# A transformer tower: running sum kept as centered features and their mean, turned back by a centering matmul

### What does this kernel compute?

```python
def _layernorm(x, axis=-1, eps=1e-05):
    m = jnp.mean(x, axis=axis, keepdims=True)
    v = jnp.var(x, axis=axis, keepdims=True)
    return (x - m) / jnp.sqrt(v + eps)

h = _L0_tok_ref(x, ...)                   # A: scale * cosine similarity * gate + bias
h = h + _L0_attn_ref(_layernorm(h), Q, E) # B: linear attention, 8 heads, causal mask
h = h + _L0_ffn_ref(_layernorm(h), ...)   # C: shared MLP + 2 of 4 experts
h = h + _L1_attn_ref(_layernorm(h), ...)  # D: window attention, windows of 64, 8 heads
h = h + _L1_ffn_ref(_layernorm(h), ...)   # E, F: y = x + 2 of 16 experts, layernorm(y) * gamma + beta
return h
```

### Which lines change?

`h_all` keeps 65 columns for a sequence in place of 64: the centered features and, in the last, the mean. The matmuls that turn a result multiply it by a 64x65 matrix (identity minus 1/64, and a column of 1/64) in place of a transposition by the identity, so that each result arrives centered with its mean beside it; the bias of the convolution is prepared in the same way once. `center` falls away for stages B to E, and their squares and scaled features are read from `h_all`. Only F, whose input is not kept, still centers. GpSimd adds features and mean separately to the output, one operation more. All five lists of `ORDER` are laid anew; the lists of PE and DVE are shown. The tiles `centered` and `total`, and their semaphores, stay for F alone.

```diff
 EPS = 1e-5
 BIG = 3.0e38
 TP = (TAPS + 1) // 2
+FM = F + 1
+HF = G * FM
 LC = L + 1
 
 
 SPLIT = {"conv": TP * 128}
 
-PLAIN = {"ident": 128, "causal": L, "band": L, "bias_conv": F, "alpha": 1, "tau": 1, "scale": 1,
+PLAIN = {"ident": 128, "causal": L, "band": L, "middle": 2 * FM, "bias_conv": FM, "alpha": 1, "tau": 1, "scale": 1,
          "q0": 2 * 128, "e0": NP0 * F,
          "gwc": E0, "w1c": 2 * 128, "w1s": F, "w2c": E0 * F, "w2s": 128, "w3c": 3 * F, "eb3": F, "gbc": E0, "rank_c": E0,
          "b1c": E0 + 1, "b2c": 3, "b3c": 1,
...
     "pe": (
-        "C.h1.1+4 E.in.4+6 D.flip.2+5 A.load.0+1 D.score.3+5 C.hs.0+4 D.mix.2+5 E.out.2+6 C.h2.0+4 C.h2.1+4 "
-        "E.out.3+6 D.flip.3+5 A.power.0+1 C.h2s.0+4 E.in.5+6 D.mix.3+5 C.mlp.0+4 E.out.4+6 D.project.0+5 "
-        "C.out.0+4 E.in.6+6 B.feat.0+2 D.out.0+5 A.conv.0+1 B.query.0+2 E.out.5+6 E.in.7+6 B.query.1+2 "
-        "E.out.6+6 A.out.0+1 B.omega.0+2 D.feat.0+4 E.out.7+6 B.zed.0+2 D.qk.0+4 B.omega.1+2 E.feat.0+5 "
-        "E.fold.0+6 D.v.0+4 E.gate.0+5 B.zed.1+2 E.in.0+5 B.omega.2+2 D.score.0+4 E.in.1+5 B.zed.2+2 "
-        "E.out.0+5 E.rows.0+5 B.omega.3+2 C.feat.0+3 D.score.1+4 D.flip.0+4 C.gate.0+3 E.in.2+5 B.zed.3+2 "
-        "D.mix.0+4 B.r.0+2 D.flip.1+4 D.score.2+4 B.out.0+2 E.in.3+5 C.h1.0+3 E.out.1+5 D.mix.1+4 C.rows.0+3"),
+        "A.conv.0+1 E.out.6+6 B.query.1+2 A.out.0+1 E.in.7+6 B.omega.0+2 D.feat.0+4 E.out.7+6 B.zed.0+2 "
+        "E.feat.0+5 D.qk.0+4 B.omega.1+2 E.gate.0+5 E.fold.0+6 D.v.0+4 B.zed.1+2 E.in.0+5 B.omega.2+2 "
+        "D.score.0+4 B.zed.2+2 E.in.1+5 E.rows.0+5 B.omega.3+2 C.feat.0+3 D.flip.0+4 D.score.1+4 D.mix.0+4 "
+        "B.zed.3+2 C.gate.0+3 E.in.2+5 B.r.0+2 E.out.0+5 B.out.0+2 D.score.2+4 D.flip.1+4 C.h1.0+3 E.in.3+5 "
+        "D.mix.1+4 C.rows.0+3 C.h1.1+3 D.score.3+4 D.flip.2+4 A.load.0+0 C.hs.0+3 D.mix.2+4 E.out.1+5 "
+        "C.h2.0+3 C.h2.1+3 E.out.2+5 D.flip.3+4 C.h2s.0+3 E.in.4+5 D.mix.3+4 C.mlp.0+3 E.out.3+5 E.in.5+5 "
+        "C.out.0+3 D.project.0+4 E.out.4+5 E.in.6+5 B.feat.0+1 A.power.0+0 D.out.0+4 E.out.5+5 B.query.0+1"),
...
     "dve": (
-        "C.soft.0+4 D.mix.0+5 C.top.0+4 B.out.0+3 E.out.0+6 C.weights.0+4 D.score.2+5 D.mix.1+5 E.out.1+6 "
-        "A.low.0+1 D.score.3+5 E.out.2+6 D.mix.2+5 B.scale.0+2 C.h2.0+4 C.h2.1+4 A.power.0+1 E.out.3+6 "
-        "C.center.0+3 F.scale.0+7 D.mix.3+5 E.out.4+6 C.out.0+4 C.var.0+3 A.gate.0+1 D.center.0+4 D.out.0+5 "
-        "D.var.0+4 E.out.5+6 E.center.0+5 A.fold.0+1 D.scale.0+4 E.out.6+6 A.out.0+1 B.omega.0+2 E.var.0+5 "
-        "E.out.7+6 C.scale.0+3 E.scale.0+5 B.center.0+1 B.omega.1+2 F.center.0+6 E.gate.0+5 E.top.0+5 "
-        "B.omega.2+2 E.weights.0+5 D.score.0+4 A.load.0+0 F.var.0+6 B.omega.3+2 D.score.1+4 C.gate.0+3 "
-        "B.var.0+1"),
+        "F.scale.0+7 B.scale.0+2 A.load.0+1 D.mix.3+5 E.out.3+6 A.low.0+1 C.out.0+4 E.out.4+6 C.var.0+3 "
+        "A.power.0+1 D.var.0+4 D.out.0+5 E.out.5+6 E.var.0+5 A.gate.0+1 D.scale.0+4 A.fold.0+1 E.out.6+6 "
+        "E.scale.0+5 A.out.0+1 B.omega.0+2 E.out.7+6 C.scale.0+3 B.var.0+1 B.omega.1+2 E.gate.0+5 E.top.0+5 "
+        "B.omega.2+2 E.weights.0+5 D.score.0+4 B.omega.3+2 F.center.0+6 D.score.1+4 D.mix.0+4 C.gate.0+3 "
+        "C.soft.0+3 C.top.0+3 B.out.0+2 C.weights.0+3 D.score.2+4 D.mix.1+4 E.out.0+5 D.score.3+4 E.out.1+5 "
+        "D.mix.2+4 F.var.0+6 C.h2.0+3 C.h2.1+3 E.out.2+5"),
...
@@ -343,7 +345,15 @@
 
         def hg(n):
 
-            return h_all[tok, bass.ds(n.index * GF, GF)]
+            return h_all[tok, bass.ds(n.index * HF, HF)]
+
+        def with_mean(ap):
+            return ap.rearrange("p (b f) -> p b f", f=FM)
+
+        def features(n):
+            return with_mean(hg(n))[:, :, 0:F]
+
+        SOURCE = {"B": "A", "C": "B", "D": "C", "E": "D"}
 
         def per_seq(ap):
...
                 pe.wait_ge(conv_folded, n())
                 nc.tensor.nop(nofuse=True)
                 for b in range(G):
-                    last = turn(p_conv[tok, b * F:(b + 1) * F], conv_t[:, b * L:(b + 1) * L], ident[0:64, 0:64])
+                    last = mm(p_conv[tok, b * FM:(b + 1) * FM], conv_t[:, b * L:(b + 1) * L], pl("middle", 0, FM, low),
+                              start=True, stop=True)
                 last.then_inc(conv_turned, 1)
 
 
...
             def turn_result(n, s, to):
                 pe.wait_ge(res_made[s], n())
                 for j in range(2):
-                    last = turn(to[tok, j * 128:(j + 1) * 128], result[s][:, j * L:(j + 1) * L], ident)
+                    last = mm(to[tok, j * 2 * FM:(j + 1) * 2 * FM], result[s][:, j * L:(j + 1) * L], pl("middle"),
+                              start=True, stop=True)
                 last.then_inc(res_turned[s], 1)
 
             def out_b(n, k):
...
@@ -767,9 +779,10 @@
 
 
             def square(n, y):
-                act.wait_ge(ln_centered[y], n())
+                act.wait_ge(ln_centered if y == "F" else h_ready[SOURCE[y]], n())
                 act.wait_ge(ln_var[y], n.prev())
-                fn(with_eps(squares[y][tok, :])[:, :, 0:F], per_seq(centered[y][tok, :]), ACT.Square,
+                nc.scalar.nop(nofuse=True)
+                fn(with_eps(squares[y][tok, :])[:, :, 0:F], per_seq(centered[tok, :]) if y == "F" else features(n), ACT.Square,
                    scale=float(F) ** -0.5).then_inc(ln_squared[y], 1)
 
...
@@ -932,6 +945,11 @@
             dve.wait_ge(first_loaded, 16)
             v.tensor_scalar(neg_alpha[:, :], pl("alpha"), -1.0, None, ALU.mult)
             v.tensor_tensor(alpha_tau[:, :], pl("alpha"), pl("tau"), ALU.mult)
+            v.tensor_reduce(bias_sum[:, :], pl("bias_conv"), axis=AX, op=ALU.add)
+            settle()
+            v.tensor_scalar(pl("bias_conv", F, 1), bias_sum[:, :], 1.0 / F, None, ALU.mult)
+            settle()
+            v.tensor_tensor(pl("bias_conv", 0, F), pl("bias_conv", 0, F), pl("bias_conv", F, 1).to_broadcast([128, F]), ALU.subtract)
             dve.wait_ge(hi_made, 1)
             v.tensor_tensor(split_lo[:, :], split_in[:, :], split_hi[:, :].bitcast(F32), ALU.subtract)\
                 .then_inc(conv_split, 1)
@@ -980,27 +998,19 @@
 
             def conv_out(n, k):
                 dve.wait_ge(conv_turned, n())
-                v.tensor_tensor(per_seq(hg(n)), per_seq(p_conv[tok, 0:GF]), over_f(gate_tok[tok, :]), ALU.mult)
-                settle()
-                v.tensor_tensor(per_seq(hg(n)), per_seq(hg(n)), over_b(pl("bias_conv", rows=tok), F),
+                v.tensor_tensor(with_mean(hg(n)), with_mean(p_conv[tok, 0:HF]), over_f(gate_tok[tok, :], FM), ALU.mult)
+                settle()
+                v.tensor_tensor(with_mean(hg(n)), with_mean(hg(n)), over_b(pl("bias_conv", rows=tok), FM),
                                 ALU.add).then_inc(h_ready["A"], 1)
 
-
-            def center(n, y, src):
-                v.tensor_reduce(total[y][tok, :], src, axis=AX, op=ALU.add)
-                settle()
-                dve.wait_ge(ln_squared[y], n.prev())
-                v.scalar_tensor_tensor(out=per_seq(centered[y][tok, :]), in0=over_f(total[y][tok, :]), scalar=-1.0 / F,
-                                       in1=src, op0=ALU.mult, op1=ALU.add).then_inc(ln_centered[y], 1)
-
-            def center_h(n, y, s):
-                dve.wait_ge(h_ready[s], n())
-                v.nop(nofuse=True)
-                center(n, y, per_seq(hg(n)))
 
             def center_y(n, k):
                 dve.wait_ge(y_psum, n())
-                center(n, "F", per_seq(p_out[tok, 0:GF]))
+                v.tensor_reduce(total[tok, :], per_seq(p_out[tok, 0:GF]), axis=AX, op=ALU.add)
+                settle()
+                dve.wait_ge(ln_squared["F"], n.prev())
+                v.scalar_tensor_tensor(out=per_seq(centered[tok, :]), in0=over_f(total[tok, :]), scalar=-1.0 / F,
+                                       in1=per_seq(p_out[tok, 0:GF]), op0=ALU.mult, op1=ALU.add).then_inc(ln_centered, 1)
 
             def variance(n, y):
                 dve.wait_ge(ln_squared[y], n())
@@ -1015,8 +1025,9 @@
                     dve.wait_ge(out_made, n.prev())
                 else:
                     dve.wait_ge(feats_psum[y], n.prev())
-                v.tensor_tensor(per_seq(normed[y][tok, :]), per_seq(centered[y][tok, :]), over_f(rstd[y][tok, :]),
-                                ALU.mult).then_inc(ln_normed[y], 1)
+                v.nop(nofuse=True)
+                v.tensor_tensor(per_seq(normed[y][tok, :]), per_seq(centered[tok, :]) if y == "F" else features(n),
+                                over_f(rstd[y][tok, :]), ALU.mult).then_inc(ln_normed[y], 1)
 
 
             def omega_step(n, b):
...
@@ -1030,7 +1041,7 @@
             def add_result(n, s, frm):
                 dve.wait_ge(res_turned[s], n())
                 cut = lambda ap: ap.rearrange("p (h j f) -> p j h f", h=2, j=2)
-                v.tensor_tensor(cut(hg(n)), frm[tok, 0:GF].rearrange("p (j h f) -> p j h f", h=2, j=2), cut(hg(n)),
```

(29 more changed lines are left out.)

### Where does the old version spend its time?

The page is one execution under the profiler, slowest core; times in us unless marked ns, Lnnn a source line. Parts: engine busy times, 40 slices in busy tenths (PEclk is TensorE's granted clock), DMA queues, the critical chain, the costliest instruction groups (busy, mean ns, idle before and its releaser), DMA issues.

```text
span 1913.6 us, 41505 instructions
## 1 busy us (share of the span) xinstructions
PE 1752.7 (92%) x13088; PEld 856.2 (45%) x13088; DVE 1403.8 (73%) x3396; ACT 1056.3 (55%) x2148; POOL 702.0 (37%) x686
## 2 busy tenths in 40 slices
PE   4678999999999999999999999999999999999875
PEld 3234544444444544444544444444544444544431
DVE  2236778778877787887878878877787887877642
ACT  2235655555665555565655555665565565655532
POOL 1011333334443333444434334443333344434433
PEclk8679999999999999999999999999999999999986
DMA  2000222222122222212222222122222211222222
GB/s 81 6 16 17 58 60 59 54 49 47 30 58 59 59 51 59 49 31 46 59 59 55 54 50 47 30 58 59 59 51 59 49 33 44 55 55 55 55 44 46
DMA packets 81080, 93.96 MB, mean 49 GB/s; under 512 B 23424, under 2 KB 80640, under 8 KB 80896
## 3 DMA queue, kind: packets, MB, share of 16 engines
q1 hardware_dynamic: 81024, 93.25, 21.5%
HBM read 88.20 MB, written 5.03 MB: 49 GB/s over the span
## 4 chain that ended last, share of the span: by engine, by line
PE 61%; DVE 15%; issue 10%; DVEq 5%; ACT 2%; POOL 2%; DMA 2%; POOLq 2%; SPq 0%; ACTq 0%
PE p_out L714 8%; PE p_in L703 7%; PE p_conv L476 6%; DVE omega L1025 5%; DVEq L991 4%; PE p_win L653 4%; PE p_bc L544 4%; PE p_win L661 3%; PE p_bc L626 3%; PE p_bc L552 3%; PE p_bc L586 3%; PE p_win L671 3%; PE p_bc L609 3%; PE p_bc L537 2%; PE p_bc L527 2%
## 5 line engine op out<-in xcount | busy, mean ns | idle before, releaser
L912 ACT ACTIVATE hid_e<-p_in,plain 128x468 f32<-128x468 f32 x512 | 304.5, 648 | 76.1 <-PE p_out L714 55.1
L1198 POOL TENSOR_TENSOR moe<-moe,pair_out 128x468 f32<-128x468 f32 x192 | 227.0, 1182 | 242.6 <-DVE pair_out L1135 242.4
L703 PE MATMUL p_in<-featsE,plain 64*128 64x468 f32 x1024 | 276.6, 607 | 7.4 <-ACT hid_e L912 6.4
L1135 DVE SCALAR_TENSOR_TENSOR pair_out<-p_out,plain,w_allE 128x468 f32<-128x468 f32 x256 | 178.8, 699 | 141.7 <-PE p_out L714 122.3
L714 PE MATMUL p_out<-hid_e,plain 128*64 128x468 f32 x1024 | 256.3, 579 | 14.3 <-DVE pair_out L1135 14.1
L544 PE MATMUL p_bc<-omega,normedB 117*64 117x468 f32 x512 | 134.3, 604 | 48.1 <-DVE omega L1025 48.1
L1178 POOL TENSOR_TENSOR rstdB<-varB,minus_half 117x4 f32<-117x4 f32 x32 | 32.5, 1017 | 393.2 <-DVE varB L1008 393.2
L1025 DVE TENSOR_TENSOR omega<-p_bc,plain 117x936 f32<-117x936 f32 x128 | 144.0, 1125 | 32.4 <-PE p_bc L537 31.7
L809 ACT ACTIVATE zed<-p_bc 128x468 f32<-128x468 f32 x128 | 71.6, 560 | 158.2 <-PE p_bc L544 158.2
L537 PE MATMUL p_bc<-queries,featsB 64*117 64x468 f32 x512 | 140.0, 603 | 8.9 <-ACT zed L809 6.0
L1184 POOL TENSOR_TENSOR k_head<-k_win,plain 128x512 f32<-128x512 f32 x128 | 135.1, 1086 | 23.2 <-ACT k_win L873 23.2
(11 more groups left out here) (205 smaller groups left out, 3546.1 us busy)
## 6 DMA issues: line engine op xcount, KB each, us to landing
w_allE<-w_dramE SPq DMA_DIRECT2D x128, 468.0 KB, 7.5
w_allC<-w_dramC SPq DMA_DIRECT2D x128, 117.0 KB
x_in<-x_dram SPq DMA_DIRECT2D x32, 250.0 KB
out_dram<-y_out SPq DMA_DIRECT2D x32, 117.0 KB
plain<-plain_dram SPq DMA_DIRECT2D x1, 2163.0 KB, 10.7
w_dramE<-w_rowsE SPq DMA_DIRECT2D x32, 29.2 KB, 1.8
w_dramC<-w_rowsC SPq DMA_DIRECT2D x32, 7.3 KB, 1.3
w_bias<-w_dramC SPq DMA_DIRECT2D x32, 7.3 KB
```

What stands on the lines that cost most here:

```text
L703: last = mm(e_in[i][:, 0:N], pl("w1e", j * 128, 128, rows), feats["E"][rows, :], start=True, stop=True)
L912: last = fn(hid_e[e % 4][:, :], e_in[i][:, 0:N], ACT.Relu, bias=pl("b1e", e, 1))
L1135: v.scalar_tensor_tensor(out=pair_out[j % 4][:, :], in0=p_out[:, 0:N], scalar=pl("b2e", j, 1), in1=w_all["E"][:, j * N:(j + 1) * N], op0=A ...
L1198: g.tensor_tensor(moe[:, :], moe[:, :], pair_out[j % 4][:, :], ALU.add).then_inc(e_added, 1)
```

### How long did it take before?

| What | before |
|---|---|
| time, median of 3 runs (lowest to highest) | 1919.61 us (1916.77 to 1923.49) |
| profiled execution, its own time / span | 1915.31 us / 1913.6 us |
| PE busy | 1752.7 us (92%) |
| DVE (VectorE) busy | 1403.8 us (73%) |
| ACT (ScalarE) / POOL (GpSimd) busy | 1056.3 us (55%) / 702.0 us (37%) |
| centering of B to E on DVE: reductions (L990) | 13.0 + 12.9 + 13.4 + 13.1 = 52.4 us |
| centering of B to E on DVE: subtractions (L993) | 29.7 + 34.3 + 13.6 + 34.1 = 111.7 us |
| turning of results on PE: L485 / L559 | 18.6 us / 15.6 + 12.6 + 12.6 = 40.8 us |
| PE's longest waits: for omega (L1025) / for pair_out (L1135) | 48.1 us / 14.1 us |
| mean granted clock of PE | 0.966 |

### What was predicted before the run?

The prediction took TensorE to bound the kernel in steady state: 1920 us, plus 35 for added matmul time, less 40 of idle time given back, less 10 at filling and emptying, gives 1905 us, range 1872 to 1940 us.

### Faster or slower?

Run time went up by 2.8%.

The changed kernel takes 1974.51 us (median of 4 runs, 1965.49 to 1975.4), the kernel before 1919.94 us beside it: ratio 1.028, 95% interval 1.0245 to 1.0316. The execution that was profiled is the fastest of the four, with a span of 1963.6 us, 50.0 us above the 1913.6 us of before.

What follows compares the result with a forecast made beforehand.

Steps and rivals of the forecast that it cites:

- the matmuls: TensorE's turns of results: float32 matmuls take two instructions where transpositions take one, adding 1.1 us per group, 35 us in all.
- idle time of TensorE given back: TensorE's steady state, mostly z steps waiting for omega: 1.2 to 1.5 us per group returns, 38 to 48 us over 32 groups.
- The first half: On VectorE: removing centering, some 5.1 us of its 44 us per group, pays where it holds up omega.
- The second half: In TensorE's list: the new order puts a matmul group ahead of most z steps; no separate size given.
- the price of the convolution's new turn: On TensorE: the turn costs as the fold does, 0.96 us per group where the transpositions take 0.58 us.
- the fill and the drain: Filling and emptying of the pipeline: four shorter normalisation chains, about 1.5 us each, should give 10 us back.
- The way to the other side: Whole kernel: TensorE idle time not given back, all added matmul time stays, about 1945 us; chance 0.31 slower by over 0.3%.
- The prediction's slower case: Whole kernel: waits only move to other engines and the added matmul time stays, about 1945 us.

### Why was the prediction wrong?

**The main cause is the order laid anew; the matmuls alone outweigh the gain as well.** The prediction looked for a gain to 1905 us, and the kernel became 2.8% slower. The two parts of the change were run apart. With the centering matmuls in the old order the kernel is 0.62% slower than before; with the new order and plain transpositions, without any centering, 1.58% slower; with the old order, transpositions and no centering at all 0.68% faster. So taking the centering from VectorE gives back 0.7% (13 us), the matmuls cost 1.3% in the old order and 1.2% in the new, and the new order costs 2.2% with the matmuls and 2.3% without them: 42 to 46 us. Busy time alone would have blamed the matmuls, since 42.2 of the 50.0 us by which the profiled execution grew are busy time of TensorE. But with the same matmuls TensorE is idle for 138.1 us in the old order and for 168.7 us in the new one.

**The step that failed: idle time of TensorE given back, 38 to 48 us.** In stage B, TensorE's z step waits for a mask product, omega, that VectorE makes. The prediction held that VectorE's centering kept it from omega, and that the new order would put a matmul group ahead of most z steps. TensorE's idle time rose instead, from 160.9 to 168.7 us, and the wait for omega from 48.1 to 55.6 us. The first half did not hold: with the centering taken away and the order and the transpositions as before, the wait for omega was 48.0 us. VectorE came late to the third omega of a group because of the selection of the experts, which stands before it and which the prediction did not price. The largest wait that the lighter VectorE did end was one for the convolution's result, 8.8 to 1.4 us. The second half held at one z step only. At the first z step of a group the wait of 0.56 us is gone in the new order, with transpositions too. But the third z step, which waits longest, lost a filler, work for TensorE to do meanwhile: it had the score matmuls of the window attention and an expert matmul group ahead of it, and has the score alone. Its wait grew from 0.80 to 1.56 us a group; by these figures the order gave back about 18 us and lost about 24 us over 32 groups, an estimate.

**The cost that was not seen: a DMA, about half of the order's price.** The prediction read the lists of PE and VectorE and not that of the DMA queue. There the new order put the 250 KB load of the next input in front of the four 468 KB DMAs that spread the expert weights of E, and the 7 KB store of the expert weights of C, later in the same queue, landed after 3.1 us in place of 1.3 us. VectorE waited 54.1 us for those weights, and 20.3 us of that reached TensorE in the profiled execution. With that load alone moved ahead, 30 us before the spreading, the store landed in 1.4 us, TensorE's wait fell to 0.4 us, and the kernel took 1949.0 us, 1.66% above before where it had been 2.8%. The Trainium skill, "DMA: Bandwidth & Descriptors", section "Queues, rings and completion order", says that each DMA engine takes up the descriptors of a ring in their order. The landing times are in line with that, 3.1 us with the load in front and 1.4 us without; no run here shows the single rings.

**The second part of the order's price: the filler of the third z step.** With the load moved ahead and the expert matmul group also put back in front of the third z step, the wait for omega fell to 27.0 us and the time from 1949.0 to 1936.05 us, 0.98% above before. The place of that group is what this run shows. VectorE itself was no later than before: it began the third omega 1.87 us behind the end of the omega matmuls before the change and 1.65 us behind it after.

**Why VectorE was no earlier: the selection beside GpSimd, read from the traces alone.** The new order has the gate of E earlier, so that the selection begins sooner, but it now runs beside GpSimd's 4.1 us of building `k_head`, and takes 5.95 us where it took 4.13 us. An operation of 226 ns took 879 ns there, another 566 ns on average over its two uses; the omega stands behind them in VectorE's list. The Trainium skill, "SBUF — State Buffer", section "Who interferes with whom", says that a VectorE instruction with two SBUF inputs contends with a GpSimd instruction that reads SBUF, and that the order of issue decides which of the two is held up. The trace agrees for these two-input operations, while a reduction of one input kept its 220 ns. No run took the overlap away alone, so what it costs the kernel is not shown.

**What stays open: about 0.4%.** It lies between the 0.98% of that last run and the 0.62% of the old order with the same matmuls. Waits of 13.3 us for the features of E and 12.6 us for the weights of E are new in that trace, but TensorE's idle time is 134.8 us, no more than the 138.1 us of the old order. Its busy time is what is longer, 1798.7 against 1788.2 us with the same 13408 instructions, and why was not found. The wait for the features alone is no lever: with the gate moved back behind the value matmuls as well, that wait went and the kernel took 1967.69 us.

**Right in kind, mis-sized: the matmuls.** The prediction put 35 us on the doubled instructions of the four turns. Their groups grew by 38.0 us (59.4 to 97.4 us busy), but the time cost was 24 us in the old order (1928.74 less 1904.74), since part of them filled waits: the wait for omega went from 48.0 to 37.3 us with the matmuls there. The prediction took the price of the convolution's new turn from the fold, a matmul step of E, and called the two the same shape; the profile lists 128x64 for the fold and 64x65 for the turn, yet the price carried over, 0.94 us a group where 0.96 us had been put.

**Mis-sized, and not shown to be its cause: the fill and the drain.** The prediction gave 10 us to shorter normalisation chains at both ends. The idle time there fell by 5 us, from 104 to 99.3 us, but with the centering left out and the order and the transpositions as before it was 102.5 us: 1.4 us come from the shorter chains alone.

**The way to the other side was named but priced too low.** The prediction's slower case, idle time not given back, was 1945 us. It assumed that the new order would be no worse than the old; the run with the new order and no centering matmuls (1950.17 us) shows that this was the wrong part to trust.

### What carries over to other kernels?

When a change also lays the order of the work anew, price the order by itself, and read the DMA queue's list as carefully as the engines': what stands ahead of a small store that someone waits for counts more than its size. Work taken from an engine is worth only the waits that it ends: look in the timeline at what the engine does just before the awaited operation, and whether that is what was removed. For each wait on a round trip between engines, count the work that stands between request and use before and after: one matmul group moved by one place was worth 13 us here.

### What did the runs show of the hardware?

- VectorE's small two-input operations run up to four times as long beside a GpSimd operation on SBUF: 226 against 879 ns for one of 117x64 elements, and 0.93 against 0.23 us for another, in one and the same trace 3.6 us apart (at 926.54 us beside GpSimd's `k_head`, at 930.14 us behind it).
- Busy time of PE is no measure of work: with the same 13088 instructions and transpositions, PE was 1751.9 us busy in the old order and 1781.5 us in the new one, where the granted clock in the middle was 0.99 in place of 1.00.
- The clock was the same with matmuls and with transpositions in the turns: the mean granted clock was 0.964 with the centering matmuls and 0.963 with transpositions in the old order, and 1.00 in the middle of both.
